# Two of 32 adds per head moved from GpSimd to an accumulating DMA

## The chip, the core and the metric

One NeuronCore of a Trainium2 chip runs the whole kernel. Its engines are TensorE (PE; PEld is its weight load), VectorE (DVE), ScalarE (ACT), GpSimd (POOL) and SyncE (SP, which here only issues DMAs), and 16 DMA engines move data between DRAM and the on-chip SBUF. The metric is the device time of one launch in microseconds.

## The reference

The kernel is one small vision tower on 4 images of 193 tokens (a class token and three copies of 64), width 64. The part around the change is the first feed-forward block, a product-key memory with 8 heads. Cut to what matters:

```python
# _pk, for each head: 64 first keys, 64 second keys, the 16 best of each
sim = jnp.einsum('pbnhd,pkhd->pbnhk', q, pk_keys)
scores, idx = jax.lax.top_k(sim, PK_TOPK)
score = scores[0][..., :, None] + scores[1][..., None, :]     # 16 x 16 sums
final_scores, pk_idx = jax.lax.top_k(score, FINAL_TOPK)       # the 16 best sums
final_scores = jax.nn.softmax(final_scores, axis=-1)
# _L0_ffn_ref
k = jnp.einsum('bnhk,bnhkd->bnhd', kv_scores, keys_table[ind])    # 64*64 rows per head
v = jnp.einsum('bnhk,bnhkd->bnhd', kv_scores, values_table[ind])
attn = causal softmax(q k);  out = (attn v) @ Wo
```

## The kernel before, in words

No gather is done. For each head the kernel forms all 64 x 64 sums of a first and a second score for all tokens, turns them into weights (zero where the sum is under the token's cut, else an exponential) and multiplies the dense weights with the head's table of 4096 rows on TensorE. The 193-token images share their tokens, so there are WIDE = 770 columns (769 distinct tokens and one of padding).

A head h is 32 steps c (2 * CH = 32). In step c the 128 partitions hold 2 of the 64 second keys (rows 2c and 2c+1, each spread over all 64 first keys). A step runs over four engines:

- SyncE, `spread` (line 339, DMA on 346): two rows of second scores are read out of DRAM (`s1d`) and broadcast to 128 partitions of slot c % 8 of `sp_sb`. It waits until the add that read the slot last, 8 steps ago, is done. `next_table` (363), `store_z` and `spread_z` share this queue.
- GpSimd, `add` (508, instruction on 513): slot + first scores of the head (`s0r`) into one of ND = 4 buffers `d_sb`. It waits for the spread, for `weigh` of step c - 4, which frees the buffer, and at c = 0 for the first scores.
- ScalarE, `exps` (711, instructions on 715): the exponential of the sums, in two halves of 384 and 386 columns, into PSUM banks 0 and 1. Each half waits until `weigh` of the step before has read that bank.
- VectorE, `weigh` (1056, instructions on 1060): zero where the sum is negative, else the exponential, into one of four `w_sb` buffers; each half waits for its half of `exps`.
- TensorE, `gather` (1455, instructions on 1463): four matmul instructions per step, accumulated over the 32 steps.

Between the steps, at places written out by hand, stand the attention of the head before (`attend`) and the top-k and cuts of the heads after (`prepare`, VectorE). What the prediction speaks of: at step 13 ScalarE copies probabilities (`probs_out`, 699 to 701); after step 15 VectorE adds to the residual (`to_residual`, 1104 and 1106). ScalarE's `best_exps` (636) is an exponential of 96 columns from SBUF to SBUF. [...]

Second scores are made for two heads at a time in `s1f` and stored to DRAM by `store_second` (334), for the first pair ahead of the heads, for the others in heads 0 and 1. `first_out` (625) writes a head's first scores into one of two buffers `s0r`. The semaphore `dp_ready` counts adds, `e_ready` and `w_ready` count halves of `exps` and of `weigh`.

Of the kernel before, what the change touches and what calls it, by code (L numbers as in the profile page):

```python
# [19 lines left out]
ALU = mybir.AluOpType  # L20
ACT = mybir.ActivationFunctionType
AX = mybir.AxisListType.X
F32 = mybir.dt.float32
# [18 lines left out]
H = 8  # L42
# [34 lines left out]


HALF_CH = CH
Q_AT, QK_AT, VW_AT, PT_AT, Y_AT = 0, 3, 7, 11, 13  # L80
QS_AT, EXP_AT, VS_AT, PTS_AT = 2, 8, 10, 13
MASK_AT, NORM_AT, RES_AT = 5, 10, 15
# [33 lines left out]
lt_stat lt_std lt_nrm lt_turned lt_shifted  # L116
cen_ready lm_xc lm_sq lm_var lm_std lm_rinv lm_spread lm_out
pk_m pk_mc xz_ready unit_done unit_out first_done next_done cut_es z_done z_out z_stored z_in s0_done s0_out
s1_stored settled even_ready
sp0 sp1 sp2 sp3 sp4 sp5 sp6 sp7 dp_ready e_ready w_ready w_used acc0_done acc_read  # L120
tab0 tab1 tab2 tab3 tab4 tab5 tab6 tab7
timed_ready q_done q_ready qk_done sc_ready nm_ready p_exp pt_done pt_ready
# [11 lines left out]
def tower(nc, xT, tokp, p64, p128, const, sel, pkw, table, wqo, fir, moe, moe_w, out):  # L134
    with ExitStack() as ctx:
# [110 lines left out]
        s0t = sb("s0t", [128, H, WIDE])  # L246
        s1f = part(s0t[:], [128, H // 2, WIDE], stage=1)
        s0r = part(s0t[:], [128, 2, WIDE], stage=1)
        s1d = nc.dram_tensor("s1d", (H // 2, 128, PITCH), F32, kind="Internal").ap()
        top_ps = ps[:, 2, 384:384 + (NTILE + 1) * TOPK].rearrange("p (n k) -> p n k", k=TOPK)  # L250
        cut_ps = ps[:, 3, 386:386 + 3 * (NTILE + 1)].rearrange("p (v n) -> p v n", v=3)
# [29 lines left out]

        def nth(h, c):

            return h * 2 * CH + c + 1

        firw = part(s0t[:], [128, NEARS, 2, D], stage=1)
        firm = part(s0t[:], [128, PAIRS], stage=1)
# [36 lines left out]
        def _(sp):  # L324
# [9 lines left out]
            def store_second(p):  # L334

                sp.wait_ge(s.unit_out, SECOND_OUT[p])
                sp.dma_start(s1d[p, :, 0:WIDE], s1f[:, p]).then_inc(s.s1_stored, 16)

            def spread(h, c):

                sp.wait_ge(s.dp_ready, nth(h, c))
                if c == 0 and h % 2 == 0:
                    sp.wait_ge(s.s1_stored, 16 * (h // 2 + 1))
                at = h * NK + 2 * c
                src = s1d.rearrange("a p n -> (a p) n")[at:at + 2]
                sp.dma_start(sp_sb[:, c % NS], src[:, 0:WIDE].unsqueeze(0).broadcast_to([NK, 2, WIDE])
                             ).then_inc(sp_in[c % NS], 16)
# [21 lines left out]
            def expert_weights(i):  # L369
                if i == 0:  # L370
                    sp.wait_ge(s.s1_stored, 16 * (H // 2))
                sp.dma_start(moew[:, i], moe_w[:, i]).then_inc(s.in_moe_w, 16)

            sp.wait_ge(s.even_ready, 1)
            store_second(0)
            for h in range(H):
                for c in range(2 * CH):
                    spread(h, c)
                    g = c // GRP
                    if c % GRP == 0 and c < CH and h > 0:  # L380
                        next_table(h, NTG // 2 + g)
                    if c % GRP == 0 and c >= CH and h < H - 1:
                        next_table(h + 1, g - NTG // 2)
                    if c == Z_STORE_AT:
                        store_z(h)
                    if c == Z_LOAD_AT:
                        spread_z(h)
                    if h == 0 and c == NS:
                        store_second(1)
                    if h == 1 and c in (0, NS):  # L390
                        store_second(2 + c // NS)
                    if h == MOEW_AT and c % 6 == 3 and c // 6 < 5:
                        expert_weights(c // 6)
# [7 lines left out]
        def _(pool):  # L401
# [104 lines left out]
            nc.gpsimd.tensor_copy(firw[0:D, 0, 0], fir_sb[0:D, PAIRS + 1 + D:PAIRS + 1 + 2 * D]).then_inc(s.fir_w, 1)  # L506

            def add(h, c):
                pool.wait_ge(sp_in[c % NS], 16 * (h * (2 * CH // NS) + c // NS + 1))
                pool.wait_ge(s.w_ready, 2 * (h * 2 * CH + c) + 2)  # L510
                if c == 0:
                    pool.wait_ge(s.s0_out, 2 * h + 2)
                tt(d_sb[:, c % ND], sp_sb[:, c % NS], s0r[:, h % 2], ALU.add).then_inc(s.dp_ready, 1)  # L513

            for h in range(H):
                for c in range(2 * CH):
                    add(h, c)

            pool.wait_ge(s.s1_stored, 16 * (H // 2))
            nc.gpsimd.memset(xpad[:, :, 0:FAR + 1], 0.0).then_inc(s.pad_ready, 1)  # L520
# [8 lines left out]
        def _(act_):  # L529
# [95 lines left out]
            def first_out(h, half):  # L625

                act.wait_ge(s.s0_done, 2 * h + half + 1)
                if half == 0 and h > 1:
                    act.wait_ge(s.dp_ready, NS + (h - 1) * 2 * CH)
                lo, hi = SPLIT[half]  # L630
                nc.scalar.copy(s0r[:, h % 2, lo:hi], ps[:, 2 + half, 0:hi - lo]).then_inc(s.s0_out, 1)  # L631

# [76 lines left out]
                        step(h, a)  # L709

            def exps(h, c):
                act.wait_ge(s.dp_ready, NS + nth(h, c))
                for a, (lo, hi) in enumerate(SPLIT):
                    act.wait_ge(s.w_ready, 2 * (h * 2 * CH + c) + a + 2 * ND - 1)
                    nc.scalar.activation(ps[:, a, 0:hi - lo], d_sb[:, c % ND, lo:hi], ACT.Exp,  # L715
                                         bias=eps_sb[:, 2:3]).then_inc(s.e_ready, 1)

            def residual_in():

# [5 lines left out]
            for h in range(H):  # L725
                for c in range(2 * CH):
                    exps(h, c)
                    if h == 0 and c == RQ_OUT:
                        residual_in()
                    if h > 0:  # L730
# [91 lines left out]
        def _(dve_):  # L822
# [233 lines left out]
            def weigh(h, c):  # L1056
                dve.wait_ge(s.w_used, h * 2 * CH + c + 1)
                for a, (lo, hi) in enumerate(SPLIT):
                    dve.wait_ge(s.e_ready, 2 * (h * 2 * CH + c) + a + 1)
                    nc.vector.scalar_tensor_tensor(w_sb[:, c % NW, lo:hi], d_sb[:, c % ND, lo:hi], 0.0, ps[:, a, 0:hi - lo],  # L1060
                                                   ALU.is_ge, ALU.mult).then_inc(s.w_ready, 1)

            def normed_kv(h):
# [740 lines left out]
```

## Time and profile before

| | |
|---|---|
| Median of 3 runs | 545.38 us (545.3 to 545.48) |
| Profiled execution, its own time | 545.97 us |
| Its span, first to last instruction | 544.2 us |
| Mean granted TensorE clock | 0.997 of full speed |
| PE busy | 524.2 us |
| POOL busy | 448.0 us |
| DVE busy | 429.1 us |
| ACT busy | 380.2 us |

All numbers of the profile come from the one profiled execution. The eight heads take the time from 57.5 us to about 482 us. Busy times are sums over the whole span, so they say nothing by themselves about who waits for whom; the rows further down are taken from the heads.

### The profile page before, as it was taken

Reading aid. Unit: us, or ns where it says so; the run is one execution under the profiler, and the core shown is the slowest. Engines: PE = TensorE matmul, PEld = TensorE weight load, DVE = VectorE, ACT = ScalarE, POOL = GpSimd, SP = SyncE. Lnnn points to the kernel's source line nnn. Section 1 sums busy time; section 2 is a strip of 40 time slices with the busy share of each in tenths; the row PEclk is TensorE's granted clock in tenths of the full one; section 3 lists DMA queues with packets and bytes.
Section 4 is the critical chain, followed back from the end, with each engine's and each line's share of the span. In section 5 each row is a group of like instructions: output and inputs, shape, how many; then the busy total and the mean of one; then the engine's idle time right before and its main releaser. Section 6 shows DMA issues by size and latency. Waiting matters only on the chain.

```text
span 544.2 us, 8529 instructions
## 1 busy us (share of the span) xinstructions
PE 524.2 (96%) x2122; PEld 307.7 (57%) x2122; DVE 429.1 (79%) x1552; ACT 380.2 (70%) x876; POOL 448.0 (82%) x352
## 2 busy tenths in 40 slices
PE   4799899999999999999999999999999999999997
PEld 3457465655565556555655565555555555566553
DVE  3359789889989998999799988988987777764323
ACT  3425687878786869687878777787778878752271
POOL 6830799999999999999999999999999999910000
PEclk9999999999999999999999999999999999999998
DMA  8004889989888999998889888888988997300000
GB/s 247 2 2 141 280 281 288 311 295 329 283 289 273 306 277 299 304 344 301 276 286 315 281 290 283 314 281 269 279 306 287 279 284 252 95 1 1 0 1 15
DMA packets 50017, 125.79 MB, mean 231 GB/s; under 512 B 5760, under 2 KB 6480, under 8 KB 49968
## 3 DMA queue, kind: packets, MB, share of 16 engines
q1 hardware_dynamic: 49680, 124.96, 70.8%
q10 hardware_dynamic: 288, 0.30, 0.2%
q8 instruction: 17, 0.28, 0.2%
q14 instruction: 32, 0.26, 0.2%
HBM read 123.43 MB, written 1.80 MB: 230 GB/s over the span
## 4 chain that ended last, share of the span: by engine, by line
PE 72%; DVE 13%; ACT 5%; issue 5%; POOL 3%; DMA 1%; SPq 0%; DVEq 0%; POOLq 0%; ACTq 0%
PE ps L1463 49%; DVE rings L1060 6%; PE ps L1581 3%; POOL rings L513 2%; ACT ps L715 2%; PE ps L1370 1%; PE ps L1500 1%; PE ps L1497 1%; PE ps L1509 1%; PE ps L1618 1%; PE ps L1610 1%; PE ps L1479 1%; PE ps L1407 1%; PE ps L1655 1%; PE ps L1530 1%
## 5 line engine op out<-in xcount | busy, mean ns | idle before, releaser
L513 POOL TENSOR_TENSOR rings<-sp_sb,s0t 128x770 f32<-128x770 f32 x256 | 420.4, 1676 | 16.0 <-ACT s0t L631 16.0
L1463 PE MATMUL ps<-rings,tab_sb 128*128 128x384 f32 (+1 forms) x1024 | 359.4, 496 | 2.8 <-issue 1.2
L715 ACT ACTIVATE ps<-rings,eps_sb 128x384 f32<-128x384 f32 (+1 forms) x512 | 278.6, 576 | 85.9 <-DVE rings L1060 70.4
L1060 DVE SCALAR_TENSOR_TENSOR rings<-rings,ps 128x384 f32<-128x384 f32 (+1 forms) x512 | 260.4, 550 | 50.9 <-ACT ps L715 43.2
L1463 PEld LDWEIGHTS ps<-rings,tab_sb 128*128 128x128 f32 x1024 | 182.7, 189 | 137.0 <-DVE rings L1060 38.4
L952 DVE MATCH_REPLACE8 zbc<-zbc,kv 128x64 f32<-128x64 f32 x96 | 19.1, 207 | 0.0
L1301 PE MATMUL ps<-const_sb 128*128 128x384 f32 x44 | 19.1, 570 | 0.0
L782 ACT ACTIVATE sp_sb<-ps,bn 128x386 f32<-128x386 f32 x16 | 10.5, 671 | 9.9 <-PE ps L1610 5.2
L956 DVE MAX8 zbc<-zbc 128x8 f32<-128x64 f32 x98 | 16.1, 212 | 0.0
L1581 PE MATMUL ps<-s0t 128*128 128x386 f32 x44 | 16.1, 501 | 0.0
L948 DVE MAX8 zbc<-kv 128x8 f32<-128x64 f32 x96 | 15.8, 211 | 0.3 <-ACT kv L601 0.3
L690 ACT ACTIVATE a<-a,amax 65x193 f32<-65x193 f32 x32 | 14.1, 441 | 0.0
L1370 PE MATMUL ps<-m_all,x_all 128*128 128x256 f32 x48 | 12.6, 392 | 0.9 <-ACT kv L601 0.8
L1497 PEld LDWEIGHTS ps<-kvh,q_sb 64*128 64x128 f32 x64 | 8.3, 186 | 8.6 <-issue 8.6
L1500 PE MATMUL ps<-kvh,q_sb 64*65 64x193 f32 x64 | 13.0, 323 | 0.0
L631 ACT COPY s0t<-ps 128x384 f32<-128x384 f32 (+1 forms) x16 | 7.6, 477 | 7.7 <-PE ps L1407 7.5
L1509 PEld LDWEIGHTS ps<-wqo_sb,kvh 64*128 64x128 f32 x64 | 8.3, 186 | 7.7 <-issue 7.7
L688 ACT ACTIVATE a<-a,amax 128x128 f32<-128x128 f32 x32 | 12.4, 387 | 0.2 <-DVE amax L1087 0.2
L1530 PEld LDWEIGHTS ps<-vw,pt 128*128 128x128 f32 x64 | 9.4, 190 | 5.3 <-DVE pt L1209 0.8
L1497 PE MATMUL ps<-kvh,q_sb 64*128 64x128 f32 x64 | 11.2, 295 | 0.3 <-DVE kvh L1072 0.3
L1301 PEld LDWEIGHTS ps<-const_sb 128*128 128x128 f32 x44 | 8.6, 214 | 4.9 <-issue 1.5
L1370 PEld LDWEIGHTS ps<-m_all,x_all 128*128 128x128 f32 x48 | 8.5, 189 | 4.7 <-ACT kv L601 2.0
(307 smaller groups left out, 537.8 us busy)
## 6 DMA issues: line engine op xcount, KB each, us to landing
sp_sb<-s1d SPq DMA_DIRECT2D x256, 385.0 KB, 4.6
tab_sb<-in_table SPq DMA_DIRECT2D x64, 256.0 KB, 4.9
zbc<-zd SPq DMA_DIRECT2D x8, 384.5 KB, 6.1
s1d<-s0t SPq DMA_DIRECT2D x4, 385.0 KB, 5.0
s0t<-in_moe_w SPq DMA_DIRECT2D x5, 256.0 KB, 5.5
zbc<-in_pkw SPq DMA_DIRECT2D x1, 256.0 KB, 4.4
wqo_sb<-in_wqo SPq DMA_DIRECT2D x1, 256.0 KB, 4.6
const_sb<-in_const ACTq DMA_DIRECT2D x1, 224.5 KB, 3.7
```

Source lines behind the costliest of these rows:

```text
L513: tt(d_sb[:, c % ND], sp_sb[:, c % NS], s0r[:, h % 2], ALU.add).then_inc(s.dp_ready, 1)
L715: nc.scalar.activation(ps[:, a, 0:hi - lo], d_sb[:, c % ND, lo:hi], ACT.Exp, bias=eps_sb[:, 2:3]).then_inc(s.e_ready, 1)
L948: last = nc.vector.max(top[:, f, n, 0:8], lists[f])
L952: last = nc.vector.match_replace(rest_sims[:, n, f], top[:, f, n, 0:8], lists[f], NEG)
L956: last = nc.vector.max(top[:, f, n, 8:16], rest_sims[:, n, f])
L1060: nc.vector.scalar_tensor_tensor(w_sb[:, c % NW, lo:hi], d_sb[:, c % ND, lo:hi], 0.0, ps[:, a, 0:hi - lo], ALU.is_ge, ALU.mult).then_inc(s ...
L1301: mm(ps[:, bank, 0:cols], ident, const_sb[:, 0:cols], start=True, stop=True)
L1370: last = mm(ps[:, bank, 256 * n:256 * n + 256].rearrange("p (k c) -> p k c", k=2), x2_all[:, lo:lo + TILE], m_all[:].rearrange("d (k c) -> ...
L1463: last = mm(ps[:, 4 + a, 0:hi - lo], tab_sb[:, c // GRP, c % GRP], w_sb[:, c % NW, lo:hi], start=(c == 0), stop=(c == 2 * CH - 1))
L1497: mm(ps[:, q, b * TILE:(b + 1) * TILE], q_sb[:, h % 2, 2 * a + b, 0:TILE], kvh[0:D, 2 * a + b, 0:TILE], start=True, stop=True)
L1500: last = mm(ps[0:n1, q + 1, b * T:(b + 1) * T], q_sb[:, h % 2, 2 * a + b, TILE:T], kvh[0:D, 2 * a + b], start=True, stop=True)
L1581: last = mm(ps[:, 2 + a, 0:2 * T], firw[:, k].rearrange("p s d -> p (s d)"), xpad[:, 2 * a:2 * a + 2, FAR - 2 * k:FAR - 2 * k + T], start= ...
```

## The change

In each head, steps 20 and 21 (`BY_DMA`) have no add on GpSimd and no spread. Instead:

- ScalarE copies the head's first scores (128 x 770) into slots 4 and 5 of `sp_sb`, after `exps` of steps 13 and 14 (`sums_begun`).
- GpSimd, ahead of add 16 (`SUM_ISSUE`), waits for the second copy (`pre_out`) and for the second scores in DRAM (`s1x_stored`), and issues one DMA with `accum_op=ALU.add`: 128 rows of 2 x 770 values out of a new DRAM tensor `s1x`, added to what the two slots hold.
- ScalarE's `exps` and VectorE's `weigh` of these steps read the slots (`sums`) in place of `d_sb`; `exps` 20 waits for the DMA (`sum_in`).
- SyncE writes the four rows of second scores of each pair of heads to `s1x` by four small DMAs after `store_second`'s large one. Spreads into slots 4 and 5 at steps 28 and 29 wait for `weigh` of steps 20 and 21.
- Counts of adds are adjusted (`nth`, `spreads`, `ADDS`).

```diff
+SUM_AT, SUM_ISSUE = 20, 16
+BY_DMA = SUM_AT, SUM_AT + 1
+ADDS = 2 * CH - len(BY_DMA)
...
+        s1x = nc.dram_tensor("s1x", (H, 2, 2 * WIDE), F32, kind="Internal").ap()
...
-            return h * 2 * CH + c + 1
+            return h * ADDS + c + 1 - sum(x <= c for x in BY_DMA)
...
+        def sums(c):
+
+            return sp_sb[:, c % NS] if c in BY_DMA else d_sb[:, c % ND]
...
                 sp.dma_start(s1d[p, :, 0:WIDE], s1f[:, p]).then_inc(s.s1_stored, 16)
+                if p:
+                    sp.wait_ge(s.s1x_stored, 64 * p)
+                for q in range(2):
+                    for j in range(2):
+                        at = q * NK + 2 * SUM_AT + j
+                        sp.dma_start(s1x[2 * p + q, j].rearrange("(k n) -> k n", k=2), s1f[at:at + 4:2, p]).then_inc(s.s1x_stored, 16)
...
-                sp.wait_ge(s.dp_ready, nth(h, c))
+                g = h * 2 * CH + c - NS
+                if g < 0:
+                    sp.wait_ge(s.dp_ready, NS)
+                elif g % (2 * CH) in BY_DMA:
+                    sp.wait_ge(s.w_ready, 2 * ND + 2 * g + 2)
+                else:
+                    sp.wait_ge(s.dp_ready, NS + nth(g // (2 * CH), g % (2 * CH)))
...
-                    spread(h, c)
+                    if c not in BY_DMA:
+                        spread(h, c)
...
-                pool.wait_ge(sp_in[c % NS], 16 * (h * (2 * CH // NS) + c // NS + 1))
+                pool.wait_ge(sp_in[c % NS], 16 * spreads(h, c))
...
+            def add_by_dma(h):
+
+                pool.wait_ge(s.s1x_stored, 64 * (h // 2 + 1))
+                pool.wait_ge(s.pre_out, h + 1)
+                nc.gpsimd.dma_start(sp_sb[:, SUM_AT % NS:SUM_AT % NS + 2].rearrange("p a n -> p (a n)"),
+                                    s1x[h].unsqueeze(0).broadcast_to([NK, 2, 2 * WIDE]), accum_op=ALU.add).then_inc(s.sum_in, 16)
+
             for h in range(H):
                 for c in range(2 * CH):
-                    add(h, c)
+                    if c == SUM_ISSUE:
+                        add_by_dma(h)
+                    if c not in BY_DMA:
+                        add(h, c)
...
             def exps(h, c):
-                act.wait_ge(s.dp_ready, NS + nth(h, c))
+                if c in BY_DMA:
+                    act.wait_ge(s.sum_in, 16 * (h + 1))
+                else:
+                    act.wait_ge(s.dp_ready, NS + nth(h, c))
...
-                    nc.scalar.activation(ps[:, a, 0:hi - lo], d_sb[:, c % ND, lo:hi], ACT.Exp,
+                    nc.scalar.activation(ps[:, a, 0:hi - lo], sums(c)[:, lo:hi], ACT.Exp,
...
+            def sums_begun(h, c):
+
+                last = nc.scalar.copy(sp_sb[:, c % NS], s0r[:, h % 2])
+                if c == BY_DMA[-1]:
+                    last.then_inc(s.pre_out, 1)
...
                     exps(h, c)
+                    if c + NS - 1 in BY_DMA:
+                        if c + NS - 1 == SUM_AT:
+                            act.wait_ge(s.s0_out, 2 * h + 2)
+                        sums_begun(h, c + NS - 1)
...
-                    nc.vector.scalar_tensor_tensor(w_sb[:, c % NW, lo:hi], d_sb[:, c % ND, lo:hi], 0.0, ps[:, a, 0:hi - lo],
+                    nc.vector.scalar_tensor_tensor(w_sb[:, c % NW, lo:hi], sums(c)[:, lo:hi], 0.0, ps[:, a, 0:hi - lo],
```

## Rows read from the trace of the kernel before

**Rows 1.** The page: busy us of each engine, with its share of the span.

```profile
PE 524.2 (96%) x2122; PEld 307.7 (57%) x2122; DVE 429.1 (79%) x1552; ACT 380.2 (70%) x876; POOL 448.0 (82%) x352
```

**Rows 2.** The page's costliest groups: busy, mean ns of one, idle before it.

```profile
L513 POOL TENSOR_TENSOR rings<-sp_sb,s0t 128x770 f32<-128x770 f32 x256 | 420.4, 1676 | 16.0 <-ACT s0t L631 16.0
...
L715 ACT ACTIVATE ps<-rings,eps_sb 128x384 f32<-128x384 f32 (+1 forms) x512 | 278.6, 576 | 85.9 <-DVE rings L1060 70.4
L1060 DVE SCALAR_TENSOR_TENSOR rings<-rings,ps 128x384 f32<-128x384 f32 (+1 forms) x512 | 260.4, 550 | 50.9 <-ACT ps L715 43.2
```

**Rows 3.** Line L513 over the whole span: ns min/median/max, and who waited for it.

```profile
L513 POOL TENSOR_TENSOR rings<-sp_sb,s0t x256: 1536/1679/1832, 57.5 to 476.0; 128x770 f32<-128x770 f32 x128
...
  ACT ps L715: 14.0, 25
```

**Rows 4.** Waits, longest first, 80 to 480 us: us in total, times, longest.

```profile
ACT ps L715 <- DVE rings L1060: 70.4, 144, 1.8
DVE rings L1060 <- ACT ps L715: 39.3, 80, 1.6
PEld ps L1463 <- DVE rings L1060: 38.1, 123, 1.0
...
ACT ps L715 <- POOL rings L513: 10.1, 17, 1.7
...
DVE rings L1060 <- PE ps L1463: 4.1, 8, 1.5
```

**Rows 5.** Window of head 3: busy us (instructions) by engine, clock, DMA share, GB/s.

```profile
core 0: us, PE busy (x) PEld busy (x) DVE busy (x) ACT busy (x) POOL busy (x), PEclk, DMA share, GB/s
...
215.00:267.60 52.60, 52.60 (x209) 30.76 (x208) 48.13 (x176) 41.83 (x98) 52.60 (x33) 1.00 0.93 316
```

**Rows 6.** Line L715 in head 5 alone, 322.0 to 375.1 us: idle before it, by releaser.

```profile
its engine sat idle before it (us, times) until:
  DVE rings L1060: 10.6, 20
who waited for it (us, times):
```

**Rows 7.** Timeline of ACT where head 5 begins: start us, us.

```profile
322.01 1.09 ACT L715 ACTIVATE ps<-rings,eps_sb 128x384 f32<-128x384 f32 x2 [0.25 <-DVE rings L1060]
```

**Rows 8.** Timeline of ACT where head 6 begins.

```profile
375.13 1.09 ACT L715 ACTIVATE ps<-rings,eps_sb 128x384 f32<-128x384 f32 x2 [0.25 <-DVE rings L1060]
```

**Rows 9.** Timeline of ACT in head 3, steps 13 to 16, and step 20.

```profile
239.12 1.09 ACT L715 ACTIVATE ps<-rings,eps_sb 128x384 f32<-128x384 f32 x2 [0.25 <-DVE rings L1060]
240.15 0.36 ACT L699 COPY pt<-ps 128x256 f32<-128x256 f32 x1
...
240.72 1.09 ACT L715 ACTIVATE ps<-rings,eps_sb 128x384 f32<-128x384 f32 x2
242.07 1.09 ACT L715 ACTIVATE ps<-rings,eps_sb 128x384 f32<-128x384 f32 x2 [0.25 <-DVE rings L1060]
243.40 1.09 ACT L715 ACTIVATE ps<-rings,eps_sb 128x384 f32<-128x384 f32 x2 [0.25 <-DVE rings L1060]
...
250.53 1.09 ACT L715 ACTIVATE ps<-rings,eps_sb 128x384 f32<-128x384 f32 x2 [0.24 <-DVE rings L1060]
```

**Rows 10.** Timeline of DVE in head 3, steps 14 and 16.

```profile
241.42 1.02 DVE L1060 SCALAR_TENSOR_TENSOR rings<-rings,ps 128x384 f32<-128x384 f32 x2 [0.26 <-ACT ps L715]
...
244.47 1.01 DVE L1060 SCALAR_TENSOR_TENSOR rings<-rings,ps 128x384 f32<-128x384 f32 x2
```

**Rows 11.** ScalarE's line L636: ns min/median/max.

```profile
L636 ACT ACTIVATE zbc<-zbc,eps_sb x8: 358/360/391, 57.2 to 408.5; 128x96 f32<-128x96 f32 x7, 128x112 f32<-128x112 f32 x1
```

**Rows 12.** SyncE's line L346: issue ns min/median/max, and issue to landing.

```profile
L346 SPq DMA_DIRECT2D sp_sb<-s1d x256: 512/513/1333, 48.2 to 464.7; - x128
...
DMA to landing us min/median/max: 3.1/4.6/7.4
```

**Rows 13.** The page's DMA queue: packets, MB, share of 16 engines' span.

```profile
q1 hardware_dynamic: 49680, 124.96, 70.8%
```

More of the change, by code:

```diff
@@ L118 @@
 pk_m pk_mc xz_ready unit_done unit_out first_done next_done cut_es z_done z_out z_stored z_in s0_done s0_out
-s1_stored settled even_ready
+s1_stored settled even_ready sum_in pre_out s1x_stored
 sp0 sp1 sp2 sp3 sp4 sp5 sp6 sp7 dp_ready e_ready w_ready w_used acc0_done acc_read
@@ L282, in nth, with spreads @@
         def nth(h, c):
-            return h * 2 * CH + c + 1
+            return h * ADDS + c + 1 - sum(x <= c for x in BY_DMA)
+        def spreads(h, c):
+            return h * sum(x % NS == c % NS and x not in BY_DMA for x in range(2 * CH)) + sum(x % NS == c % NS and x not in BY_DMA for x in range(c + 1))
+        def sums(c):
+            return sp_sb[:, c % NS] if c in BY_DMA else d_sb[:, c % ND]
         firw = part(s0t[:], [128, NEARS, 2, D], stage=1)
@@ L371, in expert_weights @@
                     sp.wait_ge(s.s1_stored, 16 * (H // 2))
+                    sp.wait_ge(s.s1x_stored, 64 * (H // 2))
                 sp.dma_start(moew[:, i], moe_w[:, i]).then_inc(s.in_moe_w, 16)
@@ L628, in first_out @@
                 if half == 0 and h > 1:
-                    act.wait_ge(s.dp_ready, NS + (h - 1) * 2 * CH)
+                    act.wait_ge(s.dp_ready, NS + (h - 1) * ADDS)
                 lo, hi = SPLIT[half]
```

## Prediction, made before the run

> **What bounds the kernel now.** First the page's busy times [rows 1] and its costliest groups [rows 2]. PE is busy for 96% of the span, POOL for 82%, and all but 28 us of POOL's time are the 256 adds of line 513. Their busy time, 420.4 us over 256, is 1.642 us an add (one alone lasts 1.54 to 1.83 us, and they overlap a little) [rows 2, 3]. They run from 57.5 to 477.9 us without a gap: line 513 has no idle time but the 16.0 us before the first [rows 2]. Read by itself, that says POOL sets the pace: 32 adds are 52.5 us a head, eight heads 420.4 us.
>
> The second look is at who waits for POOL, since a busy engine is only a bound if its work is waited for. ScalarE's exponentials (line 715) waited for an add 25 times in the whole run, 14.0 us in all [rows 3]; from 80 us on it is 17 times and 10.1 us, beside 144 waits of ScalarE for VectorE (70.4 us), 80 of VectorE for ScalarE (39.3 us) and 123 of TensorE's weight loads for VectorE (38.1 us) [rows 4]. So a second loop runs beside the adds at nearly their pace: `exps` of a half, `weigh` of the same half, `exps` of the next step's half, because both halves of PSUM are single buffers. Undisturbed, a step of it takes 1.34 us (242.07 to 243.40), of which ScalarE's pair takes 1.03 (239.12 to 240.15) and the rest is its wait for VectorE [rows 9]. What else ScalarE and VectorE have to do for the attention of the last head and the cuts of the next comes on top.
>
> The third look is a head in which POOL was never waited for. Head 5 begins at 322.01 and head 6 at 375.13 [rows 7, 8], 53.12 us, and in it line 715 waits for VectorE alone [rows 6]. That is longer than the 52.5 us of 32 adds. Other heads are a little shorter and the two take turns, but this one shows what the ScalarE/VectorE loop needs with POOL out of the way. TensorE is nearly full too (52.6 us of 52.6 in head 3, at a granted clock of 1.00 [rows 5]), but VectorE waited for it only 8 times, 4.1 us [rows 4]. So POOL has no slack, and the loop has almost none: taking work from POOL and giving some to ScalarE is a trade between two bounds.
>
> **What is taken away.** Two of 32 adds a head, 16 adds of 1.642 us: 26.3 us of POOL's time. What the end can gain is not that, but what ScalarE now waits for POOL. Of the 10.1 us after 80 us [rows 4] each of 17 waits would still be 0.25 us of waiting for VectorE, as in the undisturbed steps [rows 9]: 10.1 - 4.3 = 5.8 us. The 3.9 us before 80 us stay, as nothing of head 0 up to step 13 changes. I take 5.8; the whole 10.1 is the most, and nothing the least. What is late next is VectorE.
>
> **What ScalarE gets.** Two copies of 128x770 a head, after `exps` of steps 13 and 14. The trace has no copy this wide out of SBUF. The two activations that read SBUF take 0.36 us for 96 columns [rows 11] and 0.576 for 384 [rows 2], so 0.75 ns a column; 770 columns are 0.87 us, and 0.81 in the queue, as neighbours overlap by 0.06 (1.09 for a pair of 0.576). From below: the copy of 256 columns out of PSUM is 0.36 [rows 9], which gives 0.69 in the queue; from above: the 770 columns of one `exps` pair take 1.03. Where it stands: at step 13 ScalarE already does the three copies of line 699 and after, starts the next pair late and makes VectorE wait 0.26 us [rows 9, 10], so the whole 0.81 is added. At step 14 it has 1.34 - 1.03 = 0.31 us of waiting to fill, and 0.50 is added. Sum 1.31 us a head, 10.5 us in all; with the bounds 8.6 to 14.0. TensorE, VectorE and the attention steps behind them are queued after these `exps` and move with them.
>
> **What POOL gets.** A new wait and a DMA issue ahead of add 16. The wait is for the end of the second copy, which stands behind `exps` 14. Until now POOL ran ahead of ScalarE there (add 16 was ready when `exps` 16 wanted it: 0.25 us of idle, put down to VectorE [rows 9]). Now add 16 starts only g after the copy ends, g being the time POOL is held by the issue, and ends 1.68 later. `exps` 15 starts as the copy ends, and `exps` 16 is due 1.33 us after it [rows 9]; it comes 0.06 + g + 1.68 after, so g + 0.41 late. VectorE hides a part: `weigh` 16 started 1.07 us after its `exps` (243.40 to 244.47) and at step 14 it was 0.70 (240.72 to 241.42) [rows 9, 10], so 0.37 is covered by `to_residual` in between. Net g + 0.04, and 0.06 for semaphores: g + 0.1. Behind the waiting POOL stand adds 16 to 19, and behind them ScalarE. For g the nearest rows are SyncE's issues of a spread: 0.51 us, at most 1.33 [rows 12]. I take the longest, 1.3, because this DMA has rows of twice the bytes and an operand more, and its issue has the engine that adds. The low end is 0.51; the high end 2.6, the longest once for each operand. That is 1.4 us a head, 11.2 us in all (4.9 to 21.6). The Trainium skill, "DMA: Bandwidth & Descriptors", section "Latency and other measured facts", puts the GpSimd path's emission at about 1 us; by that the term would be 8.8 us, an estimate.
>
> **Whether the DMA is in time.** `exps` 20 wants it. From the end of the issue that is 1.68 for add 16 and 7.13 from `exps` 16 to 20 (243.40 to 250.53 [rows 9]): 8.8 us, 10.1 from the start of the issue. A spread of 385 KB lands 4.6 us after its issue [rows 12]. Of this its own bytes are 1.2 us: the queue's 124.96 MB took 70.8% of 16 engines over 544.2 us [rows 13], so 0.394 MB takes 19.4 engine-us, a sixteenth of it on each. The rest, 3.4, is fixed cost and other traffic (the DMA engines are 93% busy in head 3 [rows 5]). Twice the bytes: 5.8 us. If the destination has to be read as well: 3.4 + 4.9 = 8.3. If the engines are shared half and half with the spreads on top: 13.2. The rows are nearest to 8.3 (engines nearly full, other traffic already in the 3.4), inside 10.1, so I put the wait at nothing, with 0 and 8 x 3.1 = 25 us as its ends. The Trainium skill's "Collectives: The Full Stack", section "The bandwidth ceiling: the fold count and why AG ≠ RS ≠ AR", says that an add in a DMA costs two source reads and so half the rate; no row here shows that.
>
> **What costs nothing.** SyncE issues 30 spreads a head instead of 32, and four small stores after each `store_second`. The first four lie in the wait for `s1_stored` that `spread(0, 0)` makes anyway; the others delay SyncE by four issues of about 0.5 us [rows 12], which the eight slots (eight adds, 13 us, against 4.6 to land) hide; without that cover each would be late once. Spreads 28 and 29 now wait for `weigh` 20 and 21 and are wanted at least four steps, 5.4 us, later.
>
> **Sum.** The profiled execution took 545.97 us (span 544.2 and 1.8 around it). 545.97 - 5.8 + 10.5 + 11.2 + 0 = 561.9. The runs' median is 0.6 below the profiled one: 561.3. With all bounds low it is 545.4 - 10.1 + 8.6 + 4.9 = 548.8, with both engine terms high 545.4 - 5.8 + 14.0 + 21.6 = 575.2.
>
> **Rivals.**
> The accumulation comes late (0.13). Place: `exps` 20. Price: 8 us for each microsecond that landing exceeds 10.1; at 13.2 that is 561.3 + 25 = 586. For it: DMA engines at 93%; against it: two spreads fewer per head, and a read of the destination may overlap the write.
> POOL is held until the data has landed, so that the change doesn't relieve it at all (0.06). Then g is some 8.3 us, and the time 561.3 + 8 x 7 = 617.
> The adds are the bound after all (faster, 0.07). The three other engines would keep pace once POOL is quicker, and POOL's own row counts: 545.4 - 26.3 + 8 x 1.3 = 529.5. It decides if the loop walks a head in less than 30 x 1.642 + 1.3 = 50.6 us. For it: POOL without a gap [rows 2]. Against it: head 5 with 53.12 us and no wait for POOL [rows 6 to 8], and 70.4 us of waits for VectorE [rows 4].
> The copies fall into idle time and the issue is short (within 0.2%, 0.08). ScalarE is idle 10.8 of 52.6 us [rows 5]. Then 545.4 - 5.8 + 4.9 = 544.5, or a little above with a part of the copies. Against it: the idle time lies in pieces of 0.25 us.
>
> **Numbers.** My forecast, 549 to 575 with 561.3 as its middle, has 0.66. The range goes from 550 to 586: it leaves out the two cases at and below today's time (0.15) and POOL held (0.06), and holds nearly all of the late DMA. Faster by over 0.2% (about what a measurement of this kernel can tell from no change) 0.07, within it 0.08, slower 0.66 + 0.13 + 0.06 = 0.85.
>
> **What would show it.** Waits of line 715 for adds should be gone from most steps and stand at step 16 with g + 0.7 or so each; POOL should have idle time, 5 us a head or more, for the first time. The copies should be 0.87 us each and the `exps` after steps 13 and 14 later by 0.8 and 0.5 us. A wait of line 715 for the DMA at step 20 shows the late case; POOL still without a gap would show that I misread the bound. A head in which POOL is not waited for should still take 53 us plus the copies. An issue on POOL much shorter than 1.3, or ScalarE's copies hidden, makes the forecast too slow.

## The result, and the profile after

The changed kernel takes 570.01 us, the median of 6 runs (566.53 to 571.92), beside 545.44 us of the kernel before (6 runs, 545.3 to 550.34). The ratio is 1.043, with a 95% interval of 1.0384 to 1.0475: slower by 4.3%. The forecast was 561.3 with a range of 550 to 586, so direction and range hold, and 8.7 us are missing in the middle. The profiled execution took 570.0 us, with a span of 568.1 and a mean granted clock of 0.988 (before 544.2 and 0.997). Its span is 23.9 us longer, where the sum on record had 15.9.

The page of the kernel after: busy times, slices, the costliest groups that answer to [rows 1] and [rows 2], and the issue of the new DMA (engine, size, median us to landing).

```profile
PE 532.5 (94%) x2122; PEld 309.5 (54%) x2122; DVE 429.7 (76%) x1552; ACT 391.0 (69%) x892; POOL 431.4 (76%) x344
...
POOL 6830989997999789979997999789979997920000
...
L539 POOL TENSOR_TENSOR rings<-sp_sb,s0t 128x770 f32<-128x770 f32 x240 | 398.7, 1734 | 30.3 <-ACT s0t L667 16.0
...
L754 ACT ACTIVATE ps<-rings,eps_sb 128x384 f32<-128x384 f32 x480 | 261.2, 577 | 95.7 <-DVE rings L1109 63.8
...
L545 POOL DMA_DIRECT2D sp_sb<-s1x x8 | 7.9, 985 | 23.7 <-ACT sp_sb L759 22.0
...
L759 ACT COPY sp_sb<-s0t 128x770 f32<-128x770 f32 x16 | 13.2, 823 | 0.0
...
sp_sb<-s1x POOLq DMA_DIRECT2D x8, 770.0 KB, 7.0
```

POOL has lost 16 adds, and its row (the second line: busy tenths of the span in 40 slices) now has gaps in every head. But the gaps are not rest: 22.0 us of them stand ahead of the new issue (line 545), where POOL waits for ScalarE's second copy (line 759). The waits of the same run, largest first (total us, times, longest), show who pays, beside [rows 4] and the 14.0 us of [rows 3]:

```profile
ACT ps L754 <- DVE rings L1109: 66.3, 127, 2.5
...
ACT ps L754 <- POOL rings L539: 30.6, 34, 2.4
POOL sp_sb L545 <- ACT sp_sb L759: 22.0, 7, 3.4
...
POOL rings L539 <- DVE rings L1109: 14.1, 32, 1.0
```

With fewer adds for POOL, ScalarE waits more than twice as long for it, 30.6 us. Head 3 shows the place. ScalarE's timeline from step 12 to step 22 (start, us, then the idle time before it):

```profile
247.18 1.09 ACT L754 ACTIVATE ps<-rings,eps_sb 128x384 f32<-128x384 f32 x2 [0.25 <-DVE rings L1109]
248.21 0.82 ACT L759 COPY sp_sb<-s0t 128x770 f32<-128x770 f32 x1
...
249.51 1.10 ACT L754 ACTIVATE ps<-rings,eps_sb 128x384 f32<-128x384 f32 x2
250.53 0.83 ACT L759 COPY sp_sb<-s0t 128x770 f32<-128x770 f32 x1
251.26 1.09 ACT L754 ACTIVATE ps<-rings,eps_sb 128x384 f32<-128x384 f32 x2
254.74 1.09 ACT L754 ACTIVATE ps<-rings,eps_sb 128x384 f32<-128x384 f32 x2 [2.39 <-POOL rings L539]
256.50 1.09 ACT L754 ACTIVATE ps<-rings,eps_sb 128x384 f32<-128x384 f32 x2 [0.68 <-POOL rings L539]
...
261.52 1.09 ACT L754 ACTIVATE ps<-sp_sb,eps_sb 128x384 f32<-128x384 f32 x2 [0.25 <-DVE rings L1109]
```

And POOL's timeline of the same stretch:

```profile
252.17 0.95 POOL L545 DMA_DIRECT2D sp_sb<-s1x  x1 [3.38 <-ACT sp_sb L759]
252.78 6.96 POOL L539 TENSOR_TENSOR rings<-sp_sb,s0t 128x770 f32<-128x770 f32 x4
260.15 1.55 POOL L539 TENSOR_TENSOR rings<-sp_sb,s0t 128x770 f32<-128x770 f32 x1 [0.42 <-DVE rings L1109]
```

The second copy ends at 251.36, the issue starts at 252.17 and lasts 0.95, add 16 starts at 252.78, and `exps` 16 comes at 254.74, after 2.39 us without work. `exps` 20 (261.52) waits 0.25 us for VectorE and not for the DMA. So the steps that the forecast named are all there. To size them I took the start of each `exps` step in both traces and added the differences over the eight heads. In the table, negative is sooner.

| Where | Difference | Forecast |
|---|---|---|
| Start of the heads | 0.0 | 0 |
| Steps 13 and 14, the two copies | +7.9 | +10.5 |
| Steps 15 to 18, wait and issue | +13.9 | +11.2 |
| Step 22 of heads 2 and 6, above what this step shows in other runs | +1.8 | 0 |
| All other steps (here the forecast put the waits for POOL) | -1.2 | -5.8 |
| After the heads | +1.5 | 0 |
| Sum | +23.9 | +15.9 |

### The profile page after: what moved, and what is told of

Its sections match the earlier page's. It is cut to its first block, busy times and chain, and to the rows that moved or that the text cites. A ratio compares the mean times of both kernels' runs of the same rounds, so it can differ in the third digit from the quotient of the medians.

```text
span 568.1 us, 8530 instructions
## 1 busy us (share of the span) xinstructions
PE 532.5 (94%) x2122; PEld 309.5 (54%) x2122; DVE 429.7 (76%) x1552; ACT 391.0 (69%) x892; POOL 431.4 (76%) x344
## 3 DMA queue, kind: packets, MB, share of 16 engines
q1 hardware_dynamic: 47440, 118.75, 61.3%
q0 software_dynamic: 1152, 6.31, 6.7%
## 4 chain that ended last, share of the span: by engine, by line
PE 47%; DVE 23%; ACT 15%; issue 6%; POOL 6%; DMA 1%; DVEq 0%; ACTq 0%; POOLq 0%; SPq 0%
PE ps L1512 28%; DVE rings L1109 14%; ACT ps L754 9%; POOL rings L539 5%; PE ps L1630 3%; ACT a L726 1%; PE ps L1419 1%; PE ps L1667 1%; ACT a L724 1%; PE ps L1659 1%; PE ps L1456 1%; PE ps L1704 1%; DVE zbc L997 1%; PE ps L1546 1%; PE ps L1549 1%
## 5 line engine op out<-in xcount | busy, mean ns | idle before, releaser
L539 POOL TENSOR_TENSOR rings<-sp_sb,s0t 128x770 f32<-128x770 f32 x240 | 398.7, 1734 | 30.3 <-ACT s0t L667 16.0
L1512 PE MATMUL ps<-rings,tab_sb 128*128 128x384 f32 (+1 forms) x1024 | 365.1, 500 | 16.9 <-DVE rings L1109 15.1
L754 ACT ACTIVATE ps<-rings,eps_sb 128x384 f32<-128x384 f32 x480 | 261.2, 577 | 95.7 <-DVE rings L1109 63.8
L1109 DVE SCALAR_TENSOR_TENSOR rings<-rings,ps 128x384 f32<-128x384 f32 x480 | 244.5, 551 | 69.2 <-ACT ps L754 62.4
L545 POOL DMA_DIRECT2D sp_sb<-s1x x8 | 7.9, 985 | 23.7 <-ACT sp_sb L759 22.0
L754 ACT ACTIVATE ps<-sp_sb,eps_sb 128x384 f32<-128x384 f32 (+1 forms) x32 | 17.4, 576 | 2.5 <-DVE rings L1109 2.5
L831 ACT ACTIVATE sp_sb<-ps,bn 128x386 f32<-128x386 f32 x16 | 10.5, 671 | 11.3 <-PE ps L1667 6.1
L1109 DVE SCALAR_TENSOR_TENSOR rings<-sp_sb,ps 128x384 f32<-128x384 f32 (+1 forms) x32 | 16.3, 553 | 1.3 <-ACT ps L754 1.3
L997 DVE MAX8 zbc<-kv 128x8 f32<-128x64 f32 x96 | 15.9, 213 | 0.3 <-ACT kv L637 0.3
L759 ACT COPY sp_sb<-s0t 128x770 f32<-128x770 f32 x16 | 13.2, 823 | 0.0
```

The source lines that it names most:

```text
L754: nc.scalar.activation(ps[:, a, 0:hi - lo], sums(c)[:, lo:hi], ACT.Exp, bias=eps_sb[:, 2:3]).then_inc(s.e_ready, 1)
L997: last = nc.vector.max(top[:, f, n, 0:8], lists[f])
L1109: nc.vector.scalar_tensor_tensor(w_sb[:, c % NW, lo:hi], sums(c)[:, lo:hi], 0.0, ps[:, a, 0:hi - lo], ALU.is_ge, ALU.mult).then_inc(s.w_re ...
L1512: last = mm(ps[:, 4 + a, 0:hi - lo], tab_sb[:, c // GRP, c % GRP], w_sb[:, c % NW, lo:hi], start=(c == 0), stop=(c == 2 * CH - 1))
```

## The experiments

In all of them the times stand beside runs of the kernel before on the same chip. A "loop" figure is the difference of the way from the first `exps` to the last `weigh` to that of the kernel before, one profiled run each.

**What POOL's relief is worth.** The changed kernel, with neither copies nor DMA:

```diff
-                    if c not in BY_DMA:
-                        spread(h, c)
+                    spread(h, c)
...
-                    if c == SUM_ISSUE:
-                        add_by_dma(h)
                     if c not in BY_DMA:
                         add(h, c)
...
-                    act.wait_ge(s.sum_in, 16 * (h + 1))
+                    act.wait_ge(sp_in[c % NS], 16 * (h * (2 * CH // NS) + c // NS + 1))
```

> The kernel before with the adds of steps 20 and 21 left out and nothing in their place: their spreads stay, and exps and weigh of these steps read the slot, so the first scores are missing from two of 32 steps. It prices what the end gains from 16 adds less on GpSimd. Theory A (the loop of ScalarE and VectorE is as long as a head, GpSimd is not what the end waits for): 540 to 545 us, a gain of 1 to 6 us, with GpSimd idle for the first time. Rival B (the adds are the bound): 16 x 1.642 = 26.3 us less, 519 us, GpSimd still without a gap. Between the two, near 530, both would be at work.

Measured: 545.02 us beside 545.43, ratio 0.9992 (0.998 to 1.0005). The loop is 0.7 us shorter. So 16 adds, 26.3 us of the busiest engine but one, are worth 0.4 us, an amount that the interval does not tell from nothing, and not the 5.8 us of the forecast. Head 4 shows why. Before, ScalarE's `exps` 22 and VectorE's stretch of the same time:

```profile
305.63 1.09 ACT L715 ACTIVATE ps<-rings,eps_sb 128x384 f32<-128x384 f32 x2 [0.69 <-POOL rings L513]
307.82 1.09 ACT L715 ACTIVATE ps<-rings,eps_sb 128x384 f32<-128x384 f32 x2 [1.10 <-DVE rings L1060]
```

```profile
305.47 0.42 DVE L1081 TENSOR_TENSOR a<-ps,const_sb 128x256 f32<-128x256 f32 x1
...
306.72 0.54 DVE L1087 TENSOR_REDUCE amax<-a 65x2 f32<-65x386 f32 x1
307.19 1.01 DVE L1060 SCALAR_TENSOR_TENSOR rings<-rings,ps 128x384 f32<-128x384 f32 x2
```

The same two stretches with the two adds out (VectorE's mask and maxima shortened to the last of them):

```profile
305.24 1.09 ACT L744 ACTIVATE ps<-rings,eps_sb 128x384 f32<-128x384 f32 x2 [0.25 <-DVE rings L1095]
307.87 1.09 ACT L744 ACTIVATE ps<-rings,eps_sb 128x384 f32<-128x384 f32 x2 [1.55 <-DVE rings L1095]
```

```profile
306.78 0.54 DVE L1122 TENSOR_REDUCE amax<-a 65x2 f32<-65x386 f32 x1
307.24 1.01 DVE L1095 SCALAR_TENSOR_TENSOR rings<-rings,ps 128x384 f32<-128x384 f32 x2
```

The wait of 0.69 us for POOL is gone and `exps` 22 starts 0.39 us sooner. But VectorE works on the attention's mask and maxima without a gap until 307.2 either way, and `weigh` 22 stands behind them. ScalarE gives its gain back one step later, as a wait for VectorE of 1.55 in place of 1.10. The wait for POOL lay beside work of the engine that was late anyway. Summed over the eight heads, the way from `exps` 21 to 22 is 1.3 us shorter than before, and the way from 22 to 23 is 1.3 us longer.

**The copies alone**, into a spare tile, in the kernel before and in the one without two adds:

```diff
                     exps(h, c)
+                    if c in (13, 14):
+                        if c == 13:
+                            act.wait_ge(s.s0_out, 2 * h + 2)
+                        act.wait_ge(s.spare_done, 2 * h + c - 13)
+                        nc.scalar.copy(spare[:], s0r[:, h % 2]).then_inc(s.spare_done, 1)
```

> The kernel before, plus two copies of 128x770 first scores a head into a spare tile, after exps of steps 13 and 14; nothing reads the tile. It prices ScalarE's part alone. Theory A: in the trace of the changed kernel the exps after them came 0.73 and 0.41 us later, 1.14 us in each of seven heads, 8 us: 553 us, or 1 us less where GpSimd's own pace would have cost it anyway. Rival C (the copies fall into idle time of ScalarE, and the loss comes from elsewhere): 545.4 us.

> Both of the two before: the adds of steps 20 and 21 left out (first scores missing from these two steps) and the two copies a head into a spare tile. No DMA on GpSimd and no wait of GpSimd for ScalarE. Theory A: the first of these runs plus 8 us, 549 to 553 us, so that 17 to 21 us of the changed kernel's 570 hang on the wait and the issue at step 16. Rival B: 519 us, or up to 527 if the copies become the bound.

Measured: 552.65 us (ratio 1.0129, 1.0114 to 1.0144) with all adds, and 552.08 us (1.0118, 1.0102 to 1.0134) without two. Steps 13 and 14 take 7.95 us more in both, as they do in the changed kernel. The loop is 6.6 us longer in both: the other steps take 1.3 us less, and as this is so with all 32 adds too, the 1.2 us of the changed kernel's table can't be put down to the two adds. The relief of POOL makes no difference that these intervals could show even with the copies in. The copies have the same price in three kernels in which they stand behind these two `exps`.

**Issue one step later.**

```diff
-SUM_AT, SUM_ISSUE = 20, 16
+SUM_AT, SUM_ISSUE = 20, 17
```

> The changed kernel with the DMA issued ahead of add 17 in place of add 16, nothing else. GpSimd then has add 16 behind it while ScalarE still copies. Theory A (GpSimd's wait for the copy and the issue stand ahead of the one add that is wanted next): exps 16 no longer waits, add 17 ends about when exps 17 wants it, 13 us of the loss go and with them the lower clock: 554 to 558 us; the DMA lands 7 us after its issue, before step 20 wants it 8.4 us after. Rival D (the issue and the DMA's traffic cost the same wherever they stand): 568 to 571 us. Rival E (the DMA now comes late at step 20): over 560 with a wait of exps 20 for it.

Measured: 569.84 us, ratio 1.0425 (1.0388 to 1.0461): the same as the changed kernel, where 554 to 558 us were expected. The rival of the late DMA holds. Steps 15 to 17 are nearly free now (+0.8 us in sum), and step 19 takes 13.6 us more. The waits, the page's row of the issue, and ScalarE at step 20 of head 3:

```profile
ACT ps L754 <- DMA sp_sb<-s1x: 15.6, 8, 2.5
```

```profile
sp_sb<-s1x POOLq DMA_DIRECT2D x8, 770.0 KB, 9.2
```

```profile
264.74 1.09 ACT L754 ACTIVATE ps<-sp_sb,eps_sb 128x384 f32<-128x384 f32 x2 [1.07 <-DMA sp_sb<-s1x]
```

Now the DMA is late in each of the eight heads. It has a step less, and it also lands later: 9.2 us after its issue in place of 7.0. In the changed kernel the stall at step 16 held up everything, adds and so spreads too, and the DMA ran with less beside it. From the issue to the landing in head 3, the queue of the spreads and tables took this much in the changed kernel and, second, with the issue one step later (packets, MB, share of the 16 engines):

```profile
q1 hardware_dynamic: 96, 0.30, 10.6%
...
q1 hardware_dynamic: 563, 1.42, 45.4%
```

The stall paid for the punctuality. (In this profiled run the heads also began 4.8 us later, after a stretch at a lower clock, so its span is not compared term by term.)

**Plain copy in place of the accumulation**, from the same place:

```diff
-                                    s1x[h].unsqueeze(0).broadcast_to([NK, 2, 2 * WIDE]), accum_op=ALU.add).then_inc(s.sum_in, 16)
+                                    s1x[h].unsqueeze(0).broadcast_to([NK, 2, 2 * WIDE])).then_inc(s.sum_in, 16)
```

> The kernel with the DMA ahead of add 17, as a plain copy instead of an accumulation, so that the first scores are missing from two of 32 steps; all else the same. It prices the accumulation in the landing time, 9.2 us there. Theory G (the destination has to be read too, and an accumulating byte costs the engines twice): landing 6 to 7 us, exps 20 no longer waits, 555 to 558 us. Rival H (the landing is long because the spreads of SyncE share the engines): landing 8 to 9.5 us and 567 to 570 us.

Measured: 552.66 us, ratio 1.0122 (1.0107 to 1.0138), no more than the copies alone, and below what was expected. There is no wait for the DMA. The page, the queue's row and that of the issue:

```profile
q0 software_dynamic: 1152, 6.31, 3.0%
```

```profile
sp_sb<-s1x POOLq DMA_DIRECT2D x8, 770.0 KB, 6.4
```

The same bytes to the same place without the add: landing 6.4 us in place of 9.2, and an issue of 0.57 us (median) in place of 0.955. The queue's own row for the changed kernel, beside that of the spreads:

```profile
q1 hardware_dynamic: 47440, 118.75, 61.3%
q0 software_dynamic: 1152, 6.31, 6.7%
```

Per MB the accumulating queue took 6.7 / 6.31 = 1.06% of the engines, the spreads 61.3 / 118.75 = 0.52%: 2.1 times. Against the plain copy it is 0.067 x 568.1 to 0.030 x 550.8, 2.3 times (2.2 for the accumulating DMA with the issue at 17, 6.4% of 569.4 us). The Trainium skill, "Collectives: The Full Stack", section "The bandwidth ceiling: the fold count and why AG ≠ RS ≠ AR", says of the add in a reduce-scatter that it needs two source reads, which halves the rate. The engine time per byte here, 2.1 to 2.3 times, agrees with that; the reads themselves no run shows.

**The DMA alone.** The kernel before with all adds, the small stores to DRAM, and the accumulating DMA into a spare tile ahead of add 16, with no copy to wait for:

```diff
+                    if c == 16:
+                        if h == 0:
+                            pool.wait_ge(s.spare_set, 1)
+                        pool.wait_ge(s.s1x_stored, 64 * (h // 2 + 1))
+                        pool.wait_ge(s.spare_done, 16 * h) if h else None
+                        nc.gpsimd.dma_start(spare[:], s1x[h].unsqueeze(0).broadcast_to([NK, 2, 2 * WIDE]),
+                                            accum_op=ALU.add).then_inc(s.spare_done, 16)
                     add(h, c)
```

> The kernel before, all 32 adds kept, plus the small stores and the accumulating DMA into a tile that nothing reads, issued ahead of add 16 with no wait for ScalarE. It prices the issue on GpSimd where GpSimd has no slack. Theory A: in the changed kernel add 16 ended 1.5 us later than the copy before it and its own length account for, so 8 x 1.5 = 12 us of GpSimd's time: GpSimd's 420.4 us become 432.4, and as the loop of ScalarE and VectorE needs some 414, 556 to 558 us. Rival (the issue is cheap, the wait for the copy was all): 546 to 549 us.

Measured: 551.2 us, ratio 1.0095 (1.0078 to 1.0112), 5.3 us more and between the two expectations. From the end of add 15 to the end of add 16 it is 2.50 to 2.88 us, an add and about 1.0 more. So an issue that need not wait holds POOL for 1.0 us, 8 us in all, and not for the 1.5 that was expected; the loop hides a part of it (+6.2 in the loop of the profiled run).

**The wait alone.** The kernel without two adds and with both copies, where POOL also waits for the second copy ahead of add 16, with no DMA:

```diff
                 for c in range(2 * CH):
+                    if c == SUM_ISSUE:
+                        pool.wait_ge(s.pre_out, 2 * h + 2)
                     if c not in BY_DMA:
                         add(h, c)
```

> The kernel with the adds of steps 20 and 21 left out (first scores missing from these two steps) and the two copies a head into a spare tile, plus GpSimd's wait for the second copy ahead of add 16, with no DMA on GpSimd. It splits the stall of step 16 into wait and issue. Theory A: add 16 starts 0.05 to 0.5 us after the copy, exps 16 comes 0.5 to 1.0 us late, VectorE's own work covers up to 0.4 of it: 1 to 5 us over the kernel with the same copies and no wait (552.1), so 553 to 557 us, and the issue carries 8 to 12 of the 13.8 us that steps 15 to 17 lose in the changed kernel. Rival I (the wait is nearly all of it): 562 us or more.

Measured: 559.84 us, ratio 1.0246 (1.0179 to 1.0312), above the 553 to 557 that were expected and below the rival's 562, with a wide interval: two runs at 563.7 and 563.1 us with a mean clock of 0.979, two at 556.6 and 555.9 with 0.994. So the times don't decide, and the split rests on the profiled run. Its heads are at full clock throughout, and there the wait costs little: the loop is 8.6 us longer than before, against 6.6 with the copies alone. So 2.0 us in eight heads. The rest of this run lies after the heads, where TensorE stood at half its clock for 24 us (windows, with the columns us, busy by engine, granted clock, DMA share and GB/s):

```profile
520.00:528.70 8.70, 8.70 (x39) 4.76 (x39) 2.61 (x6) 2.69 (x5) 0.00 (x0) 1.00 0.01 2
528.70:552.60 23.90, 23.90 (x59) 13.23 (x59) 6.37 (x17) 9.50 (x17) 0.00 (x0) 0.51 0.00 0
```

Without the issue, add 16 starts 0.08 us after the copy's end (246.48 in head 3, where the copy ends at 246.40):

```profile
246.48 4.83 POOL L532 TENSOR_TENSOR rings<-sp_sb,s0t 128x770 f32<-128x770 f32 x3 [2.65 <-ACT spare L753]
```

With it, the issue starts 0.52 us after the copy (median of eight heads), holds POOL for 0.6 us more before add 16 starts (1.13 after the copy), and add 16 ends 3.06 to 3.64 after the copy in place of 1.62 to 1.90. So of the 13.9 us at steps 15 to 18 the wait is about 2 and the issue, with the half microsecond in front of it, about 12: 8 x 1.44 to 1.74. The kernel with the wait alone has no DMA traffic of this kind, so what that traffic costs, if anything, is in the 12.

**The copies and the issue early, in a tile of their own.** Both copies after `exps` 6, the DMA ahead of add 10, ten steps before its sums are wanted:

```diff
-SUM_AT, SUM_ISSUE = 20, 16
+SUM_AT, SUM_ISSUE, BEGIN = 20, 10, 6
...
+        own = sb("own", [128, 2, WIDE])
...
-            return sp_sb[:, c % NS] if c in BY_DMA else d_sb[:, c % ND]
+            return own[:, c - SUM_AT] if c in BY_DMA else d_sb[:, c % ND]
...
-                    if c + NS - 1 in BY_DMA:
-                        if c + NS - 1 == SUM_AT:
-                            act.wait_ge(s.s0_out, 2 * h + 2)
-                        sums_begun(h, c + NS - 1)
+                    if c == BEGIN:
+                        act.wait_ge(s.s0_out, 2 * h + 2)
+                        if h:
+                            act.wait_ge(s.w_ready, 2 * ND + 2 * ((h - 1) * 2 * CH + BY_DMA[-1]) + 2)
+                        for x in BY_DMA:
+                            sums_begun(h, x)
```

> The change with a tile of its own for the two sums, so that nothing ties the copies to a slot: both copies after exps of step 6, where exps 7 had 1.6 us of idle time before it in the trace before, the DMA ahead of add 10, its result wanted at step 20 as now. Theory A (the loss is made of three places: copies that delay exps, the wait and issue ahead of a wanted add, and a DMA that lands late): all three are gone, copies 1.5 us a head inside 1.6 us of idle time, issue 1.5 us a head inside the 3.3 that two adds less leave GpSimd, landing 9 us inside 10 steps: 545 to 548 us. Rival D (the DMA's issue or traffic costs by itself, wherever it stands): 553 us or more. Faster than 544 would speak against theory A too.

Measured: 546.37 us (10 runs) beside 545.93, ratio 1.0011 (0.9986 to 1.0037), the loop 0.3 us longer. All of the loss is gone, though the kernel makes the same copies and the same DMA:

```profile
L540 POOL TENSOR_TENSOR rings<-sp_sb,s0t 128x770 f32<-128x770 f32 x240 | 397.8, 1772 | 32.7 <-DVE rings L1112 16.6
...
L760 ACT COPY own<-s0t 128x770 f32<-128x770 f32 x16 | 12.4, 824 | 0.0
...
own<-s1x POOLq DMA_DIRECT2D x8, 770.0 KB, 10.3
```

Its landing is as long as with the DMA alone, 10.3 us beside 10.4, and nobody waits for it. The copies, in ScalarE's timeline of head 3, and VectorE's of the same time:

```profile
229.06 1.55 ACT L760 COPY own<-s0t 128x770 f32<-128x770 f32 x2
230.78 0.58 ACT L755 ACTIVATE ps<-rings,eps_sb 128x384 f32<-128x384 f32 x1 [0.17 <-DVE rings L1112]
```

```profile
228.43 0.42 DVE L1133 TENSOR_TENSOR a<-ps,const_sb 128x256 f32<-128x256 f32 x1
...
229.68 0.54 DVE L1139 TENSOR_REDUCE amax<-a 65x2 f32<-65x386 f32 x1
230.15 1.01 DVE L1112 SCALAR_TENSOR_TENSOR rings<-rings,ps 128x384 f32<-128x384 f32 x2
```

After `exps` 6 VectorE has a mask and maxima to do, until 230.15, and ScalarE would only have waited; both copies fit in, and it still waits 0.17 us for VectorE. In heads 3 and 5 no step up to 16 differs from the kernel before by more than 0.01 us; head 0, which has no such work, pays 1.0. So the loss is a matter of place; the tile of their own is what allows it, as slots 4 and 5 still serve adds 12 and 13 at that time. But there is no gain over the kernel before either, as the first experiment would have it: POOL stands idle 16.6 us for VectorE.

**The clock.** In heads 2 and 6 of the changed kernel the granted clock falls to half (1.2 GHz) right behind the stall. The windows of head 2 and 6, each with the stretch of the stall first, and one after the heads:

```profile
197.00:200.70 3.70, 1.70 (x6) 0.71 (x5) 2.02 (x6) 2.04 (x4) 3.70 (x3) 1.00 1.07 171
200.70:204.20 3.50, 3.17 (x6) 1.51 (x5) 3.50 (x16) 2.29 (x5) 2.82 (x3) 0.51 0.97 340
...
418.00:422.50 4.50, 2.50 (x8) 1.05 (x7) 2.81 (x9) 1.71 (x4) 4.50 (x4) 1.00 0.73 102
422.50:426.10 3.60, 3.60 (x7) 1.86 (x6) 2.94 (x6) 2.52 (x6) 3.17 (x3) 0.53 0.98 289
552.00:560.00 8.00, 8.00 (x18) 4.58 (x19) 4.64 (x9) 2.60 (x5) 0.00 (x0) 0.57 0.00 0
```

TensorE had work for 1.70 of 3.70 us in the stall (2.50 of 4.50 in head 6), and then ran for some 3.5 us at half clock with a backlog. At step 22 VectorE needs TensorE's scores, and here alone the backlog reaches the loop:

```profile
208.44 0.42 DVE L1130 TENSOR_TENSOR a<-ps,const_sb 128x256 f32<-128x256 f32 x1 [0.91 <-PE ps L1549]
```

The next kernel fills the stall with matmuls whose result nobody reads:

```diff
+                    if c == SUM_ISSUE:
+                        keep_busy(2, 2)
                     gather(h, c)
```

> The changed kernel with two full-width matmuls of an identity on TensorE (nothing reads them) ahead of gather 16 in each head, 1.3 us of work inside the 2 us in which gather 16 waits. It tests whether part of the loss is TensorE's lower clock, which the changed kernel's trace shows at 212 and 434 us, in heads 2 and 6, right after the stall of step 16, for 3.4 us each. Theory F (the stall brings the lower clock, the clock costs 1 us a time): no stretch of lower clock in the heads, 566 to 569 us. Rival (the clock has nothing to do with the stall, the fillers delay gather 16): 570 to 575 us.

Measured: 568.62 us, ratio 1.0418 (1.0401 to 1.0435). Its windows over the same parts of heads 2 and 6:

```profile
197.00:208.00 11.00, 9.70 (x33) 4.95 (x32) 9.31 (x37) 6.75 (x14) 10.32 (x7) 1.00 0.88 239
415.00:428.00 13.00, 11.96 (x45) 6.50 (x44) 8.36 (x22) 8.87 (x19) 9.47 (x8) 1.00 0.86 229
```

The full clock is back in both heads, step 22 of them is down from +1.45 and +1.21 us to +0.45 and +0.43, and all else stays: 13.9 us at steps 15 to 18, 7.9 at 13 and 14. Its profiled span is 2.2 us shorter (565.9), of which 1.6 lie after the heads. By the times alone the two can't be told apart, as the intervals overlap; the runs of the changed kernel itself spread from 566.53 to 571.92 us with their clocks (0.994 and 0.982). By one profiled run of each kernel, the clock is thus a consequence of the stall, with a price of some 2 us in the heads, and not the cause of the loss.

## Why the prediction was right, and where its sizes were off

**The bound: right.** The adds were not the bound, though POOL had no gap in [rows 2]. Two fewer a head gain 0.4 us by themselves, and the ScalarE/VectorE loop sets the pace, as head 5 [rows 6 to 8] said.

**The gain from POOL, "I take 5.8": the step that failed most.** It took ScalarE's waits for POOL beyond 0.25 us each as time that the end gets back. The experiment without the adds shows 0.4 us (0.7 in the loop). Within the changed kernel it was 1.2, and even that is not owed to the two adds, since the kernel with all adds and the copies shows 1.3. The step read only the waiting engine's line. VectorE's row at the same time, full with mask and maxima, would have shown in the trace of before that nothing was to be had: a wait of 0.69 us was followed, one step later, by one of 1.10 for VectorE. This is 4.6 us of the 8.0 missing.

**The copies, 10.5: measured 7.9.** A copy takes 0.82 us, where 0.87 was forecast, and 0.73 in the queue instead of 0.81. Steps 13 and 14 are later by 0.73 and 0.41 us, 1.14 instead of 1.31, and in seven heads instead of eight: in head 0 of the kernel before ScalarE waited 0.49 and 1.17 us for VectorE at these steps (timeline of 82 to 86 us), and the pair of copies fell into that. The place and the mechanism were right, and the two kernels with copies alone show the term undisturbed.

**Wait and issue, 11.2: measured 13.9.** The mechanism was right, its size was not. From the end of the copy to the end of add 16 the sum had 0.06 + 1.3 + 1.68 = 3.04 us; it was 3.06 to 3.64, on average 3.27. The issue by itself is recorded with 0.955 us, less than the 1.3. But POOL loses more than that record shows: 0.5 us pass between the copy's end and the start of the issue, where a plain add starts after 0.08, and the add behind the issue is longer. Against the wait alone it is 1.44 to 1.74 us a head. Besides, `exps` 15 starts 0.10 us before the end of the copy (251.26 and 251.36 in head 3), where the sum had both at one time. The two make 8 x (0.23 + 0.10) = 2.6 of the missing 2.7 us. Split by experiments, about 2 us of the 13.9 are the wait, and about 12 the issue behind it. The Trainium skill's "DMA: Bandwidth & Descriptors", section "Latency and other measured facts", gives about 1 us for the emission on the GpSimd path, which agrees with 0.955 here and with 1.0 in the kernel with the DMA alone, while the plain DMA took 0.57. The estimate of 8.8 us that was worked out from it lacked the half microsecond too.

**"So I put the wait at nothing": right here, on a thinner ground than thought.** Landing was put at 8.3 us and is 7.0, and `exps` 20 never waits for it. But 7.0 holds only since the stall quieted the other queue, as the two rows of head 3 show. Without the stall ahead of it it is 9.2 to 10.4, as three kernels show, and with the issue one step later the rival of the late accumulation comes in whole: 13.6 us at step 19. The rival had the right place, and a price of the right order. The other rivals fell: POOL is not held until the data has landed (add 16 starts 0.6 us after the start of the issue, some 6 us before the landing), the adds are not the bound, and the copies don't fall into idle time after steps 13 and 14, though they do after step 6.

**The clock, not in the sum.** 1.8 us in two heads and 1.5 after them. The filler shows that the 1.8 hang on the stall. The 1.5 don't seem to: the kernel without two adds and with no such stall has the same 6.8 us at half clock after the heads (529.4 to 536.2 us), and the same 1.5 us more there.

**The middle was partly luck.** The copies were put 2.6 us too high and the wait and issue 2.7 too low, and the two cancel. What is left of the 8.0 missing is nearly all the gain that did not come (4.6) and the half clock (3.3), and the wide range covered it.

## What to carry to other kernels

Before a wait is counted as a gain, read the row of the engine that is late next at the same time: if it is busy through the wait, the gain comes back as a wait for that engine a step later. An asynchronous transfer that takes over an add still has three prices on the engines, namely the preparation, the issue and the place of both in their queues; here the copies and the DMA cost some 24 us with their place at steps 13 to 16, and nothing measurable at steps 6 to 10. And when a transfer is just in time, ask what else ran beside it, since a stall elsewhere may be what made it so.

## What the hardware showed that was not expected

The issue of an accumulating DMA by GpSimd took 0.955 us (median), that of a plain one of the same shape 0.57, and when GpSimd came out of a wait for ScalarE's copy either began only some 0.5 us after the copy's end, while an add after the same wait began after 0.08. Why is not shown.

The first add behind such an issue is recorded longer: 252.78 to 254.71 is 1.93 us in head 3, and it is 2.19 in others, while one behind the mere wait takes 1.54 or 1.82, and one behind the plain DMA 1.56 or 1.83. So the longer add belongs to the accumulating DMA, whose recorded issue overlaps it (252.17 + 0.95 is 253.12, and the add starts at 252.78).

A stall of TensorE of about 2 us in each head was followed by half the clock in two heads of eight, and not in the others. After the heads, with the same work there, the stretch at half clock lasted 3.4 us in the profiled run of the kernel before, 6.8 in those of the changed kernel and of the one without two adds, and 23.9 in that of the kernel with the wait alone, whose runs lie 7 us apart. A difference of that size in a few runs says nothing of a change in the heads until the granted clock has been looked at.
